# First copy of the transposed keys ahead of the query exp on ACT, slot operations behind the query sum on DVE, in a three-layer fused kernel

## The chip, the cores and the metric

One core of one Trainium2 chip. The time is the device time of one execution in microseconds (us); less is better. Engines: PE (TensorE, matmul), DVE (VectorE), ACT (ScalarE), POOL (GpSimd), SP (SyncE, which issues most DMAs).

## The reference

Input x: 8 batches of 32 x 32 tokens with 128 channels. Three layers, each added to its input:

```python
# 1: self-attention over the 1024 tokens of a batch, 16-channel keys and queries
q, k, v = xf @ Wq + bq, xf @ Wk + bk, xf @ Wv + bv
x = gamma * (softmax(k q^T) @ v) + x
# 2: linear attention on layernorm(x), 8 heads of 16 channels (x reshaped to n, 128, 1024)
K = softmax over positions of (Wk x + bk);  Q = softmax over a head's 16 channels of (Wq x + bq)
t = t + Wr (context^T Q) + br,  context = K V^T per head
# 3: 8 experts, top 1, on layernorm(t); capacity 1280 tokens an expert
idx = argmax(softmax(h @ gate_w + gate_b)); pos = running count of the token within its expert
y = relu(x w1[idx] + b1) w2[idx] + b2, times the probability, 0 where pos >= capacity
t = t + y
```

## The kernel before, in words

The batches go through a software pipeline written out by hand. Each engine has its own program in the same order of turns, `turn(a, c, d, f)`: in one turn batch a is in layer 1 (steps `a_...`), batch c = a - 1 in layer 2 (`b_...`), batch d = a - 2 in layer 3's gating and scatter (`c_...`), and f = a + 1 has its queries and keys prepared. Turns 3 to 6 are a hardware loop; the others are written out. The turn with a = None, c = 7, d = 6 is marked `front_starts`, the one with only d = 7 `front_ends`; both already hold work of the first expert groups (`x_transpose`, `up`, `hidden`, `down`, `add_bias`, `clean`). After them comes the expert part: groups of 256 slots of one expert, each loaded by SP from `slot_dram`, transposed, multiplied twice on PE, cleaned on DVE and stored by SP to `y_dram`; POOL gathers the rows back.

Engines run their instructions strictly in the order written and meet only at semaphores. The order within a turn around the change:

- PE: query, value and key products (L636, L643, L627), two score products of batch a, `b_keys_t` (eight transposes of k_exp in two halves, L651, each half behind one half of the key exp), `b_context` (L659, behind `kt_done` and `vals_done`), two score products, `b_mix` (L671, behind `ctx_done`), `b_queries_t` in two halves (L666, behind q_soft, and for the second half `mix_done`), `b_out` (L676) between the last score products (L600). The next turn begins with the weighted sums (L615).
- ACT: `b_key_exp` (two halves), `b_query_exp`, `b_key_t` 0 and 1 (copies of the transposed keys, L908), then exps of batch a, `b_query_t`.
- DVE: `b_query` and `b_query_max`, `b_key_max` (L1248), then of the gating `c_position` (pos_sel L1372), `c_rows`, `c_weight`, `c_slot` (kept L1378, slot0, slot_rel L1381, slot_all, slot_i), then `b_query_sum` (sum over the exp and its reciprocal, L1268, L1271), `b_key_sum`, `b_context` (key reciprocal, ctx_m L1281) and `b_mix`.
- POOL: `b_query_sub` (q_sub, behind the query maximum), `b_query_soft` (q_soft in two halves, L1074, behind the query sum's reciprocal), then the scatters of batch d (`c_scatter`, L1086, behind `slot_ready`), with `a_bias` and the second rstd between them.

SP is not told of by the change; its queue holds the loads of x ahead, then the weights and the loads and stores of the groups.

Of the kernel before, what the change touches and what calls it, by code (L numbers as in the profile page):

```python
# [129 lines left out]
def program(nc, xt, x, const, l0_wqk, l0_bqk, l0_wv, l0_bv, gamma, l1_wk, l1_wqv, l1_wr, bk, bq, bv, br,  # L130
            gate_w, gate_b, w1, b1, w2, b2, out):
    ctx = ExitStack()
    with ctx:
# [303 lines left out]
        with nc.Block() as block:  # L437
# [404 lines left out]
            def _(act):  # L842
# [101 lines left out]
                def hidden(s, e):  # L944
                    act.wait_ge(up_psum, number(s, e) + 1)
                    past(act, down_psum, number(s, e) - 1)
                    for f in range(FT):
                        last = nc.scalar.activation(hid[odd(s, e)][:, f, :], S[odd(s, e)][:, f * GROUP * P:(f + 1) * GROUP * P],  # L948
                                                    ACT.Relu, bias=b1s[:, e, f:f + 1])
                    last.then_inc(hid_done, 1)  # L950

                def weigh(s, e):
                    act.wait_ge(y_summed, number(s, e) + 1)
                    past(act, y_stored[odd(s, e)], 16 * halved(s, e))
                    for t in range(GROUP):
                        last = nc.scalar.activation(y_sb[odd(s, e)][:, t * C:(t + 1) * C], y_sum[odd(s, e)][:, t * C:(t + 1) * C],  # L956
                                                    ACT.Identity, scale=slots_of(s, e)[0][:, t, C:C + 1])
                    last.then_inc(y_weighted, 1)

                def turn(a, c, d, f):  # L960
                    def A(step, *n):
                        if a is not None:
                            step(a, *n)

                    def B(step, *n):
                        if c is not None:
                            step(c, *n)

                    def D(step, *n):
                        if d is not None:  # L970
                            step(d, *n)


                    front_starts, front_ends = a is None and c is not None, a is None and c is None
                    A(a_stack)
                    D(c_normalize)
                    D(c_normed_t, 0)
                    D(c_normed_t, 1)
                    A(a_values)
                    B(b_normalize)  # L980
                    A(a_shift)
                    if front_ends:
                        hidden(2, 0)
                        weigh(1, 0)
                    D(c_gate_exp)
                    if front_ends:
                        weigh(2, 0)
                    B(b_values, 0)
                    A(a_exp, 0)
                    A(a_exp, 1)  # L990
                    if c is None and f is not None:
                        a_qk(f)
                    B(b_values, 1)
                    if front_starts:
                        x_transpose(0, 0)
                    B(b_key_exp)
                    B(b_query_exp)
                    B(b_key_t, 0)
                    B(b_key_t, 1)
                    if front_starts:  # L1000
                        act.wait_ge(first_w_loaded, 16 * 4)
                        hidden(0, 0)
                        x_transpose(1, 0)
                    A(a_exp, 2)
                    A(a_exp, 3)
                    if c is not None and f is not None:
                        a_qk(f)
                    B(b_query_t, 0)
                    A(a_exp, 4)
                    B(b_query_t, 1)  # L1010
                    if front_starts:
                        hidden(1, 0)
                        x_transpose(2, 0)
                        weigh(0, 0)
                    for u in range(5, R):
                        A(a_exp, u)
# [7 lines left out]
                def step(one, before, after):  # L1024
                    if after is not None:
                        x_transpose(*after)
                    hidden(*one)
                    if before is not None:
                        weigh(*before)
# [128 lines left out]
            def _(dve):  # L1158
# [316 lines left out]
                def turn(a, c, d, f):  # L1475

                    front_starts, front_ends = a is None and c is not None, a is None and c is None
                    links = {}
                    for batch_of, name, chain, per_batch in ((a, "score", score_chain, SCORE_CHAIN),
                                                             (f, "parts", parts_chain, PARTS_CHAIN),  # L1480
                                                             (c, "value", value_chain, VALUE_CHAIN),
                                                             (c, "key", key_chain, KEY_CHAIN),
                                                             (d, "gate", gate_chain, GATE_CHAIN)):
                        if batch_of is not None:
                            links[name] = (Chain(dve, chain, per_batch * batch_of), per_batch)

                    def A(step, *n):
                        if a is not None:
                            step(a, *n)

                    def B(step, *n):
                        if c is not None:
                            step(c, *n)

                    def D(step, *n):
                        if d is not None:
                            step(d, *n)

                    score, value, key, gate, parts = (links[name][0] if name in links else None
                                                      for name in ("score", "value", "key", "gate", "parts"))  # L1500
                    B(a_residual, 0, value)
                    B(b_moments, 0, value)
                    A(a_max, 0)
                    A(a_max, 1)
                    D(c_normalize)
                    A(a_max, 2)
                    B(a_residual, 1, value)
                    B(b_moments, 1, value)
                    A(a_max, 3)
                    A(a_max, 4)  # L1510
                    B(a_residual, 2, value)
                    B(b_moments, 2, value)
                    A(a_max, 5)
                    B(a_residual, 3, value)
                    B(b_moments, 3, value)
                    A(a_max, 6)
                    A(a_max, 7)
                    if a is not None:
                        B(b_normalize)
                    if front_ends:  # L1520
                        scatters_for_groups()
                        add_bias(1, 0)
                        clean(0, 0)
                    A(a_split, score)
                    D(c_logits, gate)
                    D(c_shift, gate)
                    if a is None:
                        B(b_normalize)
                    D(c_choose, gate)
                    for n in range(3):  # L1530
                        D(c_prefix, n, gate)
                    B(b_query, 0)
                    if front_ends:
                        add_bias(2, 0)
                    D(c_rank, gate)
                    B(b_query, 1)
                    B(b_query_max)
                    B(b_key_max, key)
                    D(c_position, gate)
                    D(c_rows)  # L1540
                    D(c_weight, gate)
                    D(c_slot, gate)
                    if front_ends:
                        clean(1, 0)
                        clean(2, 0)
                    B(b_query_sum, key)
                    B(b_key_sum, key)
                    B(b_context, key)
                    B(b_mix, key)
                    if f is not None:  # L1550
                        a_parts(f, parts)
                    elif a is not None:
                        sort_experts()
                    B(b_residual, key)
                    B(c_moments, key)
                    if front_starts:
                        dve.wait_ge(first_w_loaded, 16 * 4)
                        add_bias(0, 0)
                    for name, (link, per_batch) in links.items():
                        assert link.n == per_batch, (name, link.n)  # L1560
# [68 lines left out]
```

## Time and profile before

| | |
|---|---|
| runs | 557.2, 561.94, 561.52 us, median 561.52 |
| profiled execution | 563.0 us, span 561.2 us |
| mean granted PE clock | 0.957 |
| busy share of the span | PE 88%, weight loads 73%, DVE 67%, ACT 52%, POOL 41% |

The profile shows one execution. A row of the timeline is start, duration, engine, line and operation, output and inputs; in brackets how long the engine was idle before it and what released it. A row of the chain is start, duration, engine and line of one piece of the chain that ended last. Steady turns are 42 us long.

### The profile page before, as it was taken

The page shows a single profiled execution, that of the slowest core. Times are in us where ns is not written, and L with a number is a line of the kernel's source. Part 1 is how long each engine was busy: PE and PEld are TensorE (multiplying, and loading weights), DVE is VectorE, ACT ScalarE, POOL GpSimd, SP SyncE. Part 2 cuts the span into 40 slices and gives each one's busy share as a digit, 9 for nine tenths or more (in the row PEclk, how much of TensorE's full clock was granted, in tenths as well). Part 3 has the DMA queues.
Part 4 walks back from the last instruction along what each step waited for, and adds up shares of the span by engine and source line. Part 5 has one row for each costly group of instructions (what it writes and reads, how often), then busy time and mean ns, then how long its engine had stood idle before and what let it go on. Part 6 is the DMA issues. An engine that isn't in the chain of part 4 may idle for free.

```text
span 561.2 us, 11296 instructions
## 1 busy us (share of the span) xinstructions
PE 494.0 (88%) x3570; PEld 411.0 (73%) x3570; DVE 376.9 (67%) x1087; ACT 293.6 (52%) x603; POOL 228.9 (41%) x206
## 2 busy tenths in 40 slices
PE   1778899999989989989989989788899999889860
PEld 0327767967967967967967968767799999789850
DVE  2533848976976986986986976466647657674672
ACT  1252175375375375375385365256577665657540
POOL 5100123136236236236236245435230248845874
PEclk9858999999999999999999989799999999999995
DMA  4494200200200200200200106711332233443435
GB/s 148 157 429 213 76 2 1 66 10 20 89 8 19 87 7 19 88 5 19 89 5 21 53 5 171 207 33 44 87 91 72 87 99 99 146 126 96 147 125 188
DMA packets 29544, 48.45 MB, mean 86 GB/s; under 512 B 6592, under 2 KB 22720, under 8 KB 28992
## 3 DMA queue, kind: packets, MB, share of 16 engines
q1 hardware_dynamic: 24832, 37.44, 20.4%
q0 software_dynamic: 4672, 10.53, 6.2%
q8 instruction: 19, 0.31, 0.3%
q14 instruction: 21, 0.17, 0.1%
HBM read 23.63 MB, written 24.32 MB: 85 GB/s over the span
## 4 chain that ended last, share of the span: by engine, by line
PE 60%; DVE 12%; issue 7%; DMA 6%; POOL 6%; SPq 4%; ACT 3%; POOLq 0%; DVEq 0%; ACTq 0%
PE VV L615 19%; PE L L726 7%; PE SS L717 7%; PE SS L582 4%; PE SS L600 3%; DMA slot_dram<-rows,slot_i 3%; PE VV L636 3%; PE L L676 2%; DVE neg_max L1191 2%; PE VV L572 2%; PE L L627 2%; DVE probs L1466 2%; PE L L659 2%; PE L L688 2%; DVE k_max L1248 2%
## 5 line engine op out<-in xcount | busy, mean ns | idle before, releaser
L615 PEld LDWEIGHTS VV<-v,probs 128*128 128x128 f32 x1024 | 121.9, 193 | 7.9 <-issue 3.2
L615 PE MATMUL VV<-v,probs 128*128 128x129 f32 x1024 | 124.1, 277 | 0.0
L1086 POOL DMA_INDIRECT slot_dram<-rows,slot_i x56 | 56.8, 1015 | 73.0 <-DMA slot_dram<-rows,slot_i 68.9
L1191 DVE TENSOR_REDUCE neg_max<-SS 128x1 f32<-128x1024 f32 x64 | 75.4, 1212 | 13.8 <-PE SS L582 13.4
L717 PE MATMUL SS<-probs,w1s 128*128 128x256 f32 x320 | 76.1, 381 | 1.7 <-ACT probs L942 1.7
L726 PEld LDWEIGHTS L<-w2s,probs 128*128 128x128 f32 x592 | 71.8, 192 | 2.0
L726 PE MATMUL L<-w2s,probs 128*128 128x128 f32 x592 | 72.0, 275 | 0.0
L948 ACT ACTIVATE probs<-SS,b1s 128x256 f32<-128x256 f32 x160 | 62.8, 478 | 14.7 <-PE SS L717 14.2
L717 PEld LDWEIGHTS SS<-probs,w1s 128*128 128x128 f32 x320 | 57.7, 190 | 9.3 <-ACT probs L942 1.6
L878 ACT ACTIVATE probs<-SS 128x1024 f32<-128x1024 f32 x64 | 62.2, 1035 | 4.1 <-PE SS L600 4.1
L1457 DVE TENSOR_TENSOR probs<-L,b2s 128x256 f32<-128x256 f32 x37 | 15.7, 423 | 48.9 <-PE L L726 48.9
L1045 POOL TENSOR_SCALAR var_eps<-mv 128x8 f32<-128x8 f32 x16 | 4.0, 250 | 101.3 <-DVE mv L1226 95.6
L956 ACT ACTIVATE probs<-probs,xg 128x128 f32<-128x128 f32 x66 | 22.9, 396 | 37.6 <-DMA y_dram<-probs 26.8
L884 ACT ACTIVATE xn<-t_all,ln_bias,rstd 128x128 f32<-128x128 f32 (+1 forms) x64 | 25.5, 480 | 30.0 <-DVE ln_bias L1232 30.0
L600 PE MATMUL SS<-stacks 99*128 99x512 bf16 x128 | 38.5, 408 | 1.6 <-ACT probs L878 0.9
L582 PE MATMUL SS<-stacks 96*128 96x512 bf16 x128 | 36.6, 396 | 2.3 <-DVE neg_max L1191 2.1
L932 ACT ACTIVATE xnT<-L 128x512 f32<-128x512 f32 x16 | 9.4, 595 | 50.0 <-PE L L682 50.0
L1074 POOL TENSOR_TENSOR q_soft<-q_exp,q_sum 128x512 f32<-128x512 f32 x16 | 16.6, 1057 | 36.0 <-DVE q_sum L1271 36.0
L1128 POOL DMA_INDIRECT probs<-y_dram,slot_all x16 | 15.5, 969 | 33.5 <-issue 33.5
L1065 POOL TENSOR_TENSOR q_sub<-q,q_max 128x1024 f32<-128x1024 f32 x8 | 15.4, 1929 | 32.8 <-DVE q_max L1261 32.8
L1049 POOL TENSOR_TENSOR rstd<-var_eps,half 128x8 f32<-128x8 f32 x16 | 26.7, 1671 | 2.0
L600 PEld LDWEIGHTS SS<-stacks 99*128 99x128 bf16 x128 | 11.9, 101 | 21.0 <-ACT probs L878 13.6
(168 smaller groups left out, 888.2 us busy)
## 6 DMA issues: line engine op xcount, KB each, us to landing
y_dram<-t_all SPq DMA_DIRECT2D x2, 2592.0 KB, 24.9
y_dram<-probs SPq DMA_DIRECT2D x40, 128.0 KB, 1.9
xg<-slot_dram SPq DMA_DIRECT2D x33, 129.0 KB, 2.1
xT<-in_xt SPq DMA_DIRECT2D x8, 512.0 KB, 3.4
xb<-in_x SPq DMA_DIRECT2D x8, 512.0 KB, 3.3
slot_dram<-t_all SPq DMA_DIRECT2D x1, 2612.5 KB, 15.8
slot_dram<-t_all SPq DMA_DIRECT2D x1, 2612.0 KB, 10.0
w1s<-in_w SPq DMA_DIRECT2D x8, 256.0 KB, 2.7
```

The source lines that it names most:

```text
L582: last = pe.matmul(S[r % 2][:, h * 512:(h + 1) * 512], k_stack[0:STACK, r * P:(r + 1) * P], q_stack[0:STACK, h * 512:(h + 1) * 512], start ...
L600: last = pe.matmul(S[(u + 1) % 2][:, n * 512:(n + 1) * 512], q_stack[0:STACK + SHIFT, (j + n) * P:(j + n + 1) * P], k_stack[0:STACK + SHIF ...
L615: last = pe.matmul(V[w % 2][:, n * (C + 1):(n + 1) * (C + 1)], probs[:, j, (2 * w + n) * P:(2 * w + n + 1) * P], v1[:, j, :], start=(j == ...
L717: last = pe.matmul(S[odd(s, e)][:, f * GROUP * P:(f + 1) * GROUP * P], w1s[:, e, f * P:(f + 1) * P], xgT[odd(s, e)], start=True, stop=True)
L726: last = pe.matmul(down_bank(s, e)[:, t * P:(t + 1) * P], hid[odd(s, e)][:, f, t * P:(t + 1) * P], w2s[:, e, f, :], start=(f == 0), stop=( ...
L878: nc.scalar.activation(probs[:, j:j + 2, h * 512:(h + 1) * 512], S[(u + 1) % 2][:, :].rearrange("p (n i) -> p n i", n=2), ACT.Exp)\
L884: last = nc.scalar.activation(to[:, r, :], of(r), ACT.Identity, bias=ln_bias[n][:, r:r + 1], scale=rstd[n][:, r:r + 1])
L948: last = nc.scalar.activation(hid[odd(s, e)][:, f, :], S[odd(s, e)][:, f * GROUP * P:(f + 1) * GROUP * P], ACT.Relu, bias=b1s[:, e, f:f + 1])
L956: last = nc.scalar.activation(y_sb[odd(s, e)][:, t * C:(t + 1) * C], y_sum[odd(s, e)][:, t * C:(t + 1) * C], ACT.Identity, scale=slots_of( ...
L1049: nc.gpsimd.tensor_tensor(rstd[n][:, :], var_eps[n][:, :], half[:, :], ALU.pow).then_inc(rstd_ready[n], 1)
L1086: pool.indirect_dma_start(slot_dram, bass.IndirectOffsetOnAxis(ap=slot, axis=0), rows_of(d)[:, r, :], None)\
L1191: v.tensor_reduce(neg_max[:, r:r + 1], S[r % 2][:, :], AX.X, ALU.max, negate=True)\
```

## The change

Two moves, no instruction added or taken away. On ACT the first of the two copies of the transposed keys comes directly behind the key exp, the query exp behind it, then the second copy. On DVE the slot operations of batch d come behind query sum and key sum; in the turn `front_ends` they so come behind the two cleans as well.

```diff
@@ ACT, turn
                     B(b_key_exp)
+                    B(b_key_t, 0)
                     B(b_query_exp)
-                    B(b_key_t, 0)
                     B(b_key_t, 1)
@@ DVE, turn
                     D(c_weight, gate)
-                    D(c_slot, gate)
                     if front_ends:
                         clean(1, 0)
                         clean(2, 0)
                     B(b_query_sum, key)
                     B(b_key_sum, key)
+                    D(c_slot, gate)
                     B(b_context, key)
                     B(b_mix, key)
```

## Rows read from the trace of the kernel before

**Rows 1.** The page, part 4: share of the chain by engine.
```profile
PE 60%; DVE 12%; issue 7%; DMA 6%; POOL 6%; SPq 4%; ACT 3%; POOLq 0%; DVEq 0%; ACTq 0%
```
**Rows 2.** The chain in order of time, 196 to 240 us (c = 3).
```profile
213.46 2.03 PE VV L615 x16
```
**Rows 3.** Timeline of all engines, 196 to 216 us (c = 3).
```profile
201.69 1.93 POOL L1065 TENSOR_TENSOR q_sub<-q,q_max 128x1024 f32<-128x1024 f32 x1 [2.77 <-DVE q_max L1261]
...
203.05 0.64 DVE L1372 TENSOR_TENSOR pos_sel<-pos_e,one_hot 128x64 f32<-128x64 f32 x1
...
204.20 1.12 PE L651 MATMUL L<-cst,k_exp 128*128 128x128 f32 x8
...
204.51 1.05 ACT L914 ACTIVATE q_exp<-q_sub 128x1024 f32<-128x1024 f32 x1
...
205.02 0.17 DVE L1378 TENSOR_SCALAR kept<-pos 128x8 f32<-128x8 f32 x1
...
205.30 0.23 DVE L1381 SCALAR_TENSOR_TENSOR slot_rel<-slot,cst,kept 128x8 f32<-128x8 f32 x1
...
205.46 1.08 ACT L908 ACTIVATE kT<-L 128x512 f32<-128x512 f32 x2
...
205.93 1.21 DVE L1268 TENSOR_REDUCE q_sum<-q_exp 128x64 f32<-128x1024 f32 x1
...
206.20 2.02 PE L659 MATMUL L<-kT,vals 128*128 128x128 f32 x16 [0.87 <-ACT kT L908]
...
207.17 0.55 DVE L1271 RECIPROCAL q_sum<-q_sum 128x64 f32<-128x64 f32 x1
...
207.89 2.08 POOL L1074 TENSOR_TENSOR q_soft<-q_exp,q_sum 128x512 f32<-128x512 f32 x2 [4.27 <-DVE q_sum L1271]
...
208.26 0.29 DVE L1281 TENSOR_TENSOR ctx_m<-L,cst 128x128 f32<-128x128 f32 x1 [0.31 <-PE L L659]
...
209.15 0.60 PE L666 MATMUL L<-cst,q_soft 128*128 128x128 f32 x4
```
**Rows 4.** Line L1372, whole run: count, durations in ns min/median/max, first and last start.
```profile
L1372 DVE TENSOR_TENSOR pos_sel<-pos_e,one_hot x8: 215/399/642, 119.2 to 394.4; 128x64 f32<-128x64 f32 x8
```
**Rows 5.** Line L1466, whole run, the same columns.
```profile
L1466 DVE TENSOR_SCALAR probs<-probs x40: 270/284/3100, 386.2 to 546.5; 128x256 f32<-128x256 f32 x40
```
**Rows 6.** Timeline of all engines, 468.5 to 474 us.
```profile
469.28 0.95 POOL L1128 DMA_INDIRECT probs<-y_dram,slot_all  x1 [0.30 <-issue]
...
469.68 3.10 DVE L1466 TENSOR_SCALAR probs<-probs 128x256 f32<-128x256 f32 x1
...
470.25 2.36 POOL L1140 TENSOR_TENSOR t_all<-t_all,probs 128x1024 f32<-128x1024 f32 x1
```
**Rows 7.** Timeline of all engines, 325 to 366 us (c = 6).
```profile
331.69 3.65 PE L659 MATMUL L<-kT,vals 128*128 128x128 f32 x16 [0.87 <-ACT kT L908]
...
333.06 2.07 POOL L1074 TENSOR_TENSOR q_soft<-q_exp,q_sum 128x512 f32<-128x512 f32 x2 [4.24 <-DVE q_sum L1271]
...
335.38 0.29 DVE L1281 TENSOR_TENSOR ctx_m<-L,cst 128x128 f32<-128x128 f32 x1 [2.27 <-PE L L659]
```
**Rows 8.** Timeline of all engines, 366 to 412 us (c = 7).
```profile
370.99 1.07 ACT L914 ACTIVATE q_exp<-q_sub 128x1024 f32<-128x1024 f32 x1
...
372.36 1.08 ACT L908 ACTIVATE kT<-L 128x512 f32<-128x512 f32 x2 [0.30 <-PE L L651]
...
373.98 2.07 POOL L1074 TENSOR_TENSOR q_soft<-q_exp,q_sum 128x512 f32<-128x512 f32 x2 [5.01 <-DVE q_sum L1271]
...
375.16 0.29 DVE L1281 TENSOR_TENSOR ctx_m<-L,cst 128x128 f32<-128x128 f32 x1 [1.04 <-PE L L659]
...
384.51 0.17 DVE L1232 SCALAR_TENSOR_TENSOR ln_bias<-mv,rstd 128x8 f32<-128x8 f32 x1 [1.30 <-POOL rstd L1049]
```
**Rows 9.** Windows of PE, c = 6: window, length, PE busy, granted clock, DMA share, GB/s.
```profile
332.00:333.00 1.00, 1.00 (x6) 0.50 0.00 0
```
**Rows 10.** Windows of PE, expert part.
```profile
476.00:478.00 2.00, 0.68 (x7) 1.00 0.43 106
```

## The prediction

> **What bounds the kernel now.** I read the page's chain shares first: TensorE (PE) carries 60% of the chain that ended last, DVE 12% [rows 1]. So the kernel is a PE program with places where PE waits, and an edit of ACT's and DVE's order matters only there. Next I read the chain in order of time over one steady turn, the one in which batch 3 is in its attention part (c = 3, turn a = 4), and then the timeline of all engines over the same stretch. From the next turn's first weighted sum at 213.46 on [rows 2] the chain lies on PE almost without a break, and ahead of it, back to the query transposes (first half 209.15 [rows 3]), on PE with short waits. Before that the chain runs through DVE: key maximum, gating and slot operations in DVE's order, query sum at 205.93, reciprocal at 207.17, then POOL's two q_soft multiplications from 207.89 (2.08 together) and so into the transposes [rows 3]. In this order the slot block (five instructions, 205.02 to 205.93, 0.91 us) stands ahead of the query sum. The query exp on ACT was over at 205.56 (204.51 + 1.05), so DVE came to the query sum 0.37 us after its data. A second strand nearly ties: key exp, eight key transposes on PE (204.20), two kT copies on ACT (205.46, 1.08 together), context product on PE (206.20), ctx_m on DVE (208.26), mix [rows 3]. Both strands end in the query transposes and the output product: whatever delays the later one delays PE and, as the rest of the turn is PE in its own order, the whole turn.
>
> **ACT: first kT copy ahead of the query exp.** Nothing is added; two instructions change places. The copy needs the first four key transposes. Four transposes take 0.60 (the query's), so with the first of them at 204.20 the copy can start at about 204.83 [rows 3]. ACT is free for the query exp at 204.51, so it idles 0.3 and then spends half of the two copies' 1.08, about 0.5, before the exp: 205.3 to 206.36 instead of 204.51 to 205.56, 0.8 later. The second copy comes at 206.26, 0.3 later than now; the first is 0.6 earlier. The context product starts earlier and then waits for the second half, ending at about 208.0 instead of 208.22: at most 0.25 gained on that strand. The query sum starts at 206.40, 0.47 later than now, even with the slot block out of its way. That part alone loses.
>
> **DVE: the slot block behind query sum and key sum.** Query sum 206.40 to 207.61, reciprocal to 208.19, POOL's q_soft (0.17 behind the reciprocal, as now) from 208.36 to 210.44. The key sum comes at 208.1, the block at 208.25. Queued behind the block on DVE are the key reciprocal and ctx_m, which PE (mix, then the query transposes behind it in its queue) waits for. Without any hindrance the block takes its 0.91, the key reciprocal 0.2, and ctx_m starts at 209.35, 1.09 later than now.
>
> But the block now runs beside POOL, where it did not before. What the trace shows of DVE beside POOL's two-input instructions: pos_sel, a DVE instruction with two inputs in SBUF, started at 203.05 and took 0.64 against a least of 0.215; it ended at 203.69, as POOL's q_sub (201.69 + 1.93 = 203.62) let go [rows 3, 4]. Clean's first instruction L1466, 0.284 in the median, took 3.10 at 469.68 and ended at 472.78, just after POOL's add (470.25 + 2.36 = 472.61) [rows 5, 6]. The block's second and third instructions are of pos_sel's sort (rank_w and pos, slot0 and kept, all in SBUF). ctx_m, which reads PSUM and SBUF, took 0.29 beside q_soft [rows 3] and is not held up itself; it is held up by its place in DVE's queue. Two q_soft instructions follow each other without a gap. L1466 at 469.68 began while POOL issued an indirect DMA (469.28 to 470.23) and did not get in before the add that followed at once [rows 6]; I take it that slot_rel does not get in between the two q_soft either and goes on at 210.44. Then 0.08 to its end, 0.40 for the two slot writes (slot_rel now ends at 205.53, the next instruction starts at 205.93), 0.2 for the key reciprocal: ctx_m at 211.12, 2.86 later than now. PE now comes to the mix product about 0.16 later than ctx_m would let it, so the turn is **2.7 us** longer.
>
> The Trainium skill, SBUF — State Buffer, section "Who interferes with whom", says that a DVE instruction with two SBUF inputs contends with a GpSimd instruction that reads SBUF, that the first to issue keeps the port pair for its whole instruction, and that the other blocks fully. The trace's pos_sel agrees (0.64 against 0.215). Read strictly ("for the whole instruction"), the lock comes free between the two q_soft, which is the second rival below.
>
> **The turns.** c = 1 to 5 have all of this: 5 x 2.7 = 13.5. c = 0 has no slot block; there only the exp's 0.8 delay counts, bounds 0 and 0.8, taken 0.4. In c = 6 PE ran the context product at the lower of its two clocks (3.65 against 2.02) and ctx_m came only at 335.38 [rows 3, 7]. q_soft's end, 335.13 now, moves by some 0.6 (between 0.47 and 0.8) to 335.7, and ctx_m to 336.4: 1.0. In c = 7 the first expert group's product stands ahead of the key transposes on PE: kT could start only at 372.36, while the exp started at 370.99 [rows 8]. Behind the copy it starts at 372.84, 1.85 later; q_soft (373.98, 2.07 for two) ends at 377.90, ctx_m comes at 378.58 instead of 375.16: 3.4. This delay goes through residual, moments and POOL's rstd to the ln_bias for which DVE waits at 384.51 [rows 8], and everything of the last batch, the first group's clean, its store and the loads behind it on SP's queue follow that: 3.4 late into the expert part.
>
> **What I cost at nothing.** POOL's first scatter of a batch stands behind q_soft on POOL; it now waits up to 0.6 more for the slots. POOL has idle time between scatters, so inside the loop that is covered by the longer turn; in c = 7 the delay is in the 3.4. In the last turn the slots of batch 7 come behind two cleans, ten instructions; L1466's median of 0.284 [rows 5] makes 3 us of them, and the wider ones take longer, so some 4 us; the scatters ahead hide part of it, and the groups that need this batch are loaded only late in the expert part. If that cover is gone, it costs up to 4 us at one place.
>
> **PE's clock.** A PE pause of some 2.2 us arises in each turn ahead of the mix product. In c = 6 the granted clock fell to 0.50 [rows 9] after two shorter pauses with sparse work between; the price there was 3.65 - 2.02 = 1.63. In the expert part PE was busy 0.68 of 2.00 us and the clock stayed at 1.00 [rows 10]. Bounds: 0 and five times 1.63, 8.2; I take two turns, 3.3.
>
> **The sum.** 13.5 + 0.4 + 1.0 + 3.4 + 3.3 = 21.6, made against the profiled execution: 563.0 becomes 584.6. The runs' median is 561.52, so the forecast is 583. The shown runs lie between 557.2 and 561.94; 1% is about what can be told from no change.
>
> **Rivals.**
> 1. *The slot block is not held up* (its instructions have eight elements a row and might slip in). Then ctx_m is 1.09 late, a turn 0.95: 4.75; c = 0 0.4; c = 6 nothing (PE set ctx_m there); c = 7 1.85 through POOL: 7.0, that is 568.5. Against it: pos_sel is small too (64 a row) and waited.
> 2. *slot_rel gets in between the two q_soft.* It ends at 209.5, ctx_m comes at 210.1, 1.85 late, a turn 1.7: 8.5 + 0.4 + 0.1 + 2.4 = 11.4, 573. It needs the two slot writes, with one SBUF tensor each, to run beside the second q_soft; L1466, also with one, did not run beside the add [rows 6].
> 3. *Not slower: the query sum gains what left its path.* Its price is the 0.37 us of DVE lateness in the loop turns: 5 x 0.37 = 1.9, 560. It decides this way only if the query exp ends no more than 0.37 later than now and the block fits ahead of ctx_m; it has 0.3 us there (between key reciprocal and 208.26) and needs 0.91, and the exp is 0.8 later. Little speaks for it.
>
> **Chances and range.** Forecast (held up until q_soft's end, with or without the clock) 0.63, with its own range 580 to 588; rival 1 0.15; rival 2 0.15; rival 3 0.05; the rest, slower still, 0.02. The range goes from rival 1 to the forecast with the clock lost in all turns: 568 to 589. Slower by over 1%: forecast, rival 2 and half of rival 1 or a little more, 0.87. Within 1%: what is left of rival 1 and part of rival 3, 0.10. Faster 0.03.
>
> **What would show it.** In the changed profile: query exp in the loop turns some 0.8 after the key exp's end and behind one kT copy; query sum starting with the exp's end, no longer with the slots' end; slot_rel or slot0 lengthened from 0.23 to about 2 us beside q_soft; ctx_m with no wait for PE ahead of it and some 2.9 us later against the key maximum; turns of 44.7 instead of 42.0; c = 7's ln_bias 3.4 later against its key maximum. The prediction is wrong if slot_rel keeps its 0.23, if ctx_m still waits for PE, or if a turn grows by less than 1.5.

## The result and the profile after

| | before | changed |
|---|---|---|
| median of 4 runs each (us) | 560.34 (557.2 to 561.94) | 579.51 (577.63 to 581.77) |
| profiled execution, span | 563.0, 561.2 | 577.63, 575.8 |

The ratio is 1.0346, 95% interval 1.0313 to 1.0378: some 19 us slower. 583 was forecast, range 568 to 589.

The first fence is the timeline of the changed kernel, all engines, in the steady turn c = 3 (start, duration, engine, line, output and inputs, and in brackets the idle time ahead with its releaser). To compare with [rows 3], count from the key maximum, which began at 201.60 before and at 203.14 here.

```profile
203.14 1.23 DVE L1248 TENSOR_REDUCE k_max<-L 128x1 f32<-128x1024 f32 x1
...
206.38 0.60 ACT L908 ACTIVATE kT<-L 128x512 f32<-128x512 f32 x1 [0.23 <-PE L L651]
206.87 1.05 ACT L914 ACTIVATE q_exp<-q_sub 128x1024 f32<-128x1024 f32 x1
...
207.95 1.22 DVE L1268 TENSOR_REDUCE q_sum<-q_exp 128x64 f32<-128x1024 f32 x1 [1.43 <-ACT q_exp L914]
...
209.76 0.16 DVE L1379 SCALAR_TENSOR_TENSOR slot<-rank_w,pos 128x8 f32<-128x8 f32 x1
209.92 2.07 POOL L1074 TENSOR_TENSOR q_soft<-q_exp,q_sum 128x512 f32<-128x512 f32 x2 [4.77 <-DVE q_sum L1271]
209.95 1.05 DVE L1381 SCALAR_TENSOR_TENSOR slot_rel<-slot,cst,kept 128x8 f32<-128x8 f32 x1
...
211.13 0.89 DVE L1383 TENSOR_SCALAR slot_all<-slot_rel,cst 128x8 f32 x1
211.94 0.22 DVE L1385 TENSOR_SCALAR slot_i<-slot_rel,cst 128x8 int32<-128x8 f32 x1
...
212.14 0.27 DVE L1281 TENSOR_TENSOR ctx_m<-L,cst 128x128 f32<-128x128 f32 x1
...
212.46 0.49 PE L671 MATMUL L<-wr,ctx_m 128*128 128x128 f32 x2 [1.57 <-DVE ctx_m L1281]
...
217.08 2.05 PE L615 MATMUL VV<-v,probs 128*128 128x129 f32 x16
```

Query exp: 3.73 us behind the key maximum, 2.91 before. Query sum 4.81 (4.33). slot_rel began 0.03 behind q_soft and took 1.05 instead of 0.23, slot_all 0.89. ctx_m has no idle bracket any more (before it waited 0.31 for PE): it ran when DVE came to it, at 9.00 instead of 6.66. The mix product on PE in its turn waited 1.57 for ctx_m. The turn is 44.02 long, 41.93 before.

The whole between key maxima, before and after: the turn begun by c = 0 41.49 to 41.82, those by c = 1 to 5 209.31 to 220.69 in sum (growing 2.11, 2.12, 2.09, 2.94, 2.12), c = 6 40.92 to 43.09; from c = 7's key maximum to the end of the span 193.14 to 196.92. That makes 0.33 + 11.38 + 2.17 + 3.78 = 17.7. The part ahead of c = 0 was 3.0 shorter in the changed kernel's profile (73.27 against 76.29); in the profiles of the nine kernels below it ends between 73.7 and 76.2, so it scatters from one execution to the next. 17.7 less these 3.0 is, but for rounding, the spans' difference of 14.6.

In c = 7 the exp stands behind a copy that PE lets go late (the same columns; answers to [rows 8]):

```profile
383.21 0.60 ACT L908 ACTIVATE kT<-L 128x512 f32<-128x512 f32 x1 [1.25 <-PE L L651]
383.71 1.05 ACT L914 ACTIVATE q_exp<-q_sub 128x1024 f32<-128x1024 f32 x1
...
386.67 2.07 POOL L1074 TENSOR_TENSOR q_soft<-q_exp,q_sum 128x512 f32<-128x512 f32 x2 [6.31 <-DVE q_sum L1271]
...
388.89 0.27 DVE L1281 TENSOR_TENSOR ctx_m<-L,cst 128x128 f32<-128x128 f32 x1
...
399.44 0.17 DVE L1232 SCALAR_TENSOR_TENSOR ln_bias<-mv,rstd 128x8 f32<-128x8 f32 x1 [1.29 <-POOL rstd L1049]
```

With the key maximum at 378.87 (368.01 before), exp 4.84 instead of 2.98, ctx_m 10.02 instead of 7.15, ln_bias 20.57 instead of 16.50.

### The profile page after: what moved, and what is told of

It is laid out like the page before. It is cut to its first block, busy times and chain, and to the rows that moved or that the text cites. A ratio compares the mean times of both kernels' runs of the same rounds, so it can differ in the third digit from the quotient of the medians.

```text
span 575.8 us, 11296 instructions
## 1 busy us (share of the span) xinstructions
PE 498.0 (86%) x3570; PEld 410.9 (71%) x3570; DVE 383.0 (67%) x1087; ACT 294.4 (51%) x603; POOL 229.9 (40%) x206
## 4 chain that ended last, share of the span: by engine, by line
PE 64%; DVE 13%; DMA 6%; issue 5%; POOL 4%; ACT 4%; SPq 3%; POOLq 0%; DVEq 0%; ACTq 0%
PE VV L615 18%; PE SS L717 9%; PE L L726 8%; PE SS L582 4%; PE SS L600 3%; DMA slot_dram<-rows,slot_i 3%; PE VV L636 3%; PE L L676 3%; PE VV L643 3%; DVE neg_max L1191 2%; PE L L627 2%; PE VV L572 2%; PE L L688 2%; DVE probs L1466 2%; DVE q_sum L1268 2%
## 5 line engine op out<-in xcount | busy, mean ns | idle before, releaser
L615 PEld LDWEIGHTS VV<-v,probs 128*128 128x128 f32 x1024 | 123.4, 195 | 7.6 <-issue 2.8
L615 PE MATMUL VV<-v,probs 128*128 128x129 f32 x1024 | 125.5, 280 | 0.0
```

The costliest lines, as they stand in the source:

```text
L615: last = pe.matmul(V[w % 2][:, n * (C + 1):(n + 1) * (C + 1)], probs[:, j, (2 * w + n) * P:(2 * w + n + 1) * P], v1[:, j, :], start=(j == ...
```

## The experiments

The theory: what costs is the slot block beside POOL's q_soft, held up by its operands, with ctx_m behind it in DVE's queue; the late exp adds to it. The rivals: the late exp is all of it; or the block counts by its own length, in queue order. All ratios are against the kernel before in runs on the same chip.

**1. ACT's move alone.**

```diff
-                    B(b_query_exp)
                     B(b_key_t, 0)
+                    B(b_query_exp)
```

> Only the first kT copy ahead of the query exp; the slot operations stay ahead of the query sum. Theory (the loss is mostly the slot block held up beside POOL's q_soft, with ctx_m queued behind it on DVE): query exp about 0.8 us later against the key maximum in the loop turns, query sum 0.5 later, ctx_m unchanged or 0.1 earlier, a turn 0.45 longer; c = 7 1.85 longer. In all 4 to 5 us slower than before. Rival (the delayed query exp is the loss): 15 us or more slower, as much as the whole change.

568.11 us, ratio 1.0100 (1.0042 to 1.0158). Timeline, c = 3:

```profile
202.62 1.23 DVE L1248 TENSOR_REDUCE k_max<-L 128x1 f32<-128x1024 f32 x1
...
206.36 1.05 ACT L914 ACTIVATE q_exp<-q_sub 128x1024 f32<-128x1024 f32 x1
...
207.44 1.22 DVE L1268 TENSOR_REDUCE q_sum<-q_exp 128x64 f32<-128x1024 f32 x1 [0.40 <-ACT q_exp L914]
...
209.38 0.27 DVE L1281 TENSOR_TENSOR ctx_m<-L,cst 128x128 f32<-128x128 f32 x1
```

Exp 0.82 later, query sum 0.48 later and now waiting for the exp, ctx_m 0.1 later (not earlier: DVE comes to it late), the turn 42.34, 0.41 longer. The earlier first copy brings nothing. The move is a loss by itself, but by the ratio 5.6 of 19 us (4 to 5 were expected): the first rival falls.

**2. DVE's move alone.** ACT as before, the slot operations where the change has them.

> Only the slot operations behind query sum and key sum; ACT as before. Theory: query sum 0.34 us earlier against the key maximum, slot_rel and slot_all held up beside q_soft to about 1 us each, ctx_m 1.5 later than before, loop turns 1.35 longer, c = 7 1.0; in all 7 to 9 us slower. Rival (the instructions count by their own length, in the order of DVE's queue): slot_rel stays at 0.23, ctx_m at most 0.2 later, in all between no change and 1 us slower.

571.17 us, ratio 1.0170 (1.0121 to 1.0218). Timeline, c = 3:

```profile
203.25 1.22 DVE L1248 TENSOR_REDUCE k_max<-L 128x1 f32<-128x1024 f32 x1
...
207.24 1.22 DVE L1268 TENSOR_REDUCE q_sum<-q_exp 128x64 f32<-128x1024 f32 x1 [0.61 <-ACT q_exp L914]
209.21 2.08 POOL L1074 TENSOR_TENSOR q_soft<-q_exp,q_sum 128x512 f32<-128x512 f32 x2 [3.96 <-DVE q_sum L1271]
209.24 1.05 DVE L1381 SCALAR_TENSOR_TENSOR slot_rel<-slot,cst,kept 128x8 f32<-128x8 f32 x1
210.42 0.90 DVE L1383 TENSOR_SCALAR slot_all<-slot_rel,cst 128x8 f32 x1
211.43 0.27 DVE L1281 TENSOR_TENSOR ctx_m<-L,cst 128x128 f32<-128x128 f32 x1
```

The query sum does come 0.34 earlier, as the move intends by its place, and still ctx_m comes at 8.18, 1.52 later, and the turn is 43.20, 1.27 longer. The block held up costs more than the query sum gains; the second rival falls.

Of the 9.5 us in all (7 to 9 were expected), 3.2 are by the profile in c = 6, which the expectation left out: the turn is 44.09 instead of 40.92, though ctx_m comes 0.06 earlier there. POOL's scatters wait for the late slots, and the last of them before the second rstd ends 4.0 us behind the moments that this rstd needs; DVE waits for it:

```profile
368.19 0.17 DVE L1232 SCALAR_TENSOR_TENSOR ln_bias<-mv,rstd 128x8 f32<-128x8 f32 x1 [3.08 <-POOL rstd L1049]
```

The two moves alone sum to 2.7%, together they cost 3.5%. The turn c = 3 shows one reason: 0.41 + 1.27 = 1.68, together 2.09. Alone, ACT's move costs only 0.41 in c = 3, where DVE came to the query sum 0.34 late anyway; with ctx_m queued behind the block and q_soft, the exp's 0.82 counts in full (ctx_m 9.00 against 8.18, turn 44.02 against 43.20). DVE's lateness is not the whole reason: in c = 1 the query sum was not late before (3.99 behind the key maximum), and yet the moves cost 0.36 and 1.21 alone and 2.11 together. There mix ended 0.15 behind q_soft in the kernel before, and the transposes need both. In c = 7 ctx_m is 0.72 and 1.04 later alone, 2.87 together. By the profiles the turns c = 1 to 5 cost 2.9 more together than the two sums (0.85 of it the clock in c = 4, see below) and the stretch from c = 7 on 1.4 more, but c = 6 costs 1.39 and 3.17 alone and only 2.17 together.

**3. Slot operations behind mix, ACT as before** (in c = 7 at their old place).

```diff
                     D(c_weight, gate)
-                    D(c_slot, gate)
+                    if a is None:
+                        D(c_slot, gate)
...
                     B(b_mix, key)
+                    if a is not None:
+                        D(c_slot, gate)
```

> ACT as before; the slot operations behind mix, out of the way of query sum and of ctx_m, in the turns that have a batch in layer 1 (in the turn where the first expert group starts, at their old place). Theory: query sum 0.34 us earlier, the second half of the query transposes up to 0.17 earlier (then mix holds them), a loop turn 0.1 to 0.3 shorter, in all 0.5 to 1.5 us faster than before, hard to tell from no change. Rival (the block costs wherever it stands on DVE): as slow as the second kernel, 1 us slower or more.

563.28 us, ratio 1.0024 (0.9987 to 1.0061): no difference to be told. The loop turns are as before (41.92 in c = 3). The query sum is 0.34 earlier, but mix comes at 7.84 behind the key maximum in both kernels, and the second query transposes wait for it:

```profile
208.61 0.35 DVE L1287 SCALAR_TENSOR_TENSOR mix<-L,k_sum,mix_bias 128x128 f32<-128x128 f32 x1 [0.90 <-PE L L671]
...
209.11 0.63 PE L666 MATMUL L<-cst,q_soft 128*128 128x128 f32 x4 [0.20 <-DVE mix L1287]
```

The block costs nothing in the loop; what the query strand gained, the context strand took, and the 0.1 to 0.3 expected of a turn did not come.

**4. The changed kernel with the slot operations behind mix.**

```diff
                     B(b_key_sum, key)
-                    D(c_slot, gate)
                     B(b_context, key)
                     B(b_mix, key)
+                    D(c_slot, gate)
```

> The changed kernel with one thing more: the slot operations behind mix instead of ahead of the key reciprocal and ctx_m. Theory (ctx_m's place behind the held-up block makes the loss): ctx_m back to about 6.6 us behind the key maximum, slot_rel held up or not, the loop turns 0.45 longer than before, c = 7 about 2; in all 4 to 6 us slower than before, so some 14 of the change's 19 us given back. Rival (the late query exp and what comes of it on POOL is the loss): 15 us or more slower still.

568.92 us, ratio 1.0134 (1.0084 to 1.0184): 2.1 points of the change's 3.5 given back. Timeline, c = 3 (key maximum at 200.12):

```profile
206.88 0.27 DVE L1281 TENSOR_TENSOR ctx_m<-L,cst 128x128 f32<-128x128 f32 x1
206.90 2.07 POOL L1074 TENSOR_TENSOR q_soft<-q_exp,q_sum 128x512 f32<-128x512 f32 x2 [4.77 <-DVE q_sum L1271]
...
209.10 0.23 DVE L1381 SCALAR_TENSOR_TENSOR slot_rel<-slot,cst,kept 128x8 f32<-128x8 f32 x1
```

ctx_m at 6.76, slot_rel 0.23 once q_soft is over, the turn 42.33 as in the first kernel. So in the loop the loss of DVE's move is its place ahead of ctx_m and beside q_soft. The 7.5 us in all are 1.5 above the upper end of what I expected. The excess lies behind c = 7's key maximum (5.5 longer than before, 2.1 in experiment 1): the scatters wait for the slots, and the third now ends 2.1 us behind the moments and holds POOL's rstd up, and the exp comes at 5.57 instead of experiment 1's 4.84, as PE waited for a load of the first expert group ahead of the key transposes.

**5 to 7. Five instructions of one kind beside q_soft.** In the kernel before, behind the key sum, in the turns with slot operations; results unused.

```diff
                     B(b_key_sum, key)
+                    if c is not None and d is not None:
+                        for m in range(5):
+                            v.tensor_reduce(spare_cols[:, m, :], cst[:, 64 * m:64 * m + 64].rearrange("p (r e) -> p r e", r=R), AX.X, ALU.add)
...
+                            v.tensor_tensor(spare_cols[:, m, :], cst[:, 64 * m:64 * m + R], cst[:, 64 * m + R:64 * m + 2 * R], ALU.add)
...
+                            v.tensor_scalar(spare_cols[:, m, :], cst[:, 64 * m:64 * m + R], 1.0, None, ALU.add)
                     B(b_context, key)
```

> The kernel before, with five additional reductions of constants (one input in SBUF, 64 elements a row each, some 0.22 us) behind the key sum, where the change puts the slot operations, in the turns that have those; their results are not used. Theory (an instruction is held up beside q_soft by its operands): none of the five is longer than 0.25, ctx_m 0.7 to 0.8 us later, loop turns 0.5 to 0.7 longer, in all 3 to 4 us slower. Rival (DVE as a whole is slowed beside POOL): the five take a microsecond and more each, 8 us or more slower.

> The same with five additions of two constants (two inputs in SBUF, 8 elements a row, some 0.16 us each when alone) in place of the five reductions; results not used. Theory: the one that meets q_soft's start is held up by about 1 us, and the next one by the second q_soft too, ctx_m 1.5 to 2 us later, loop turns 1.3 to 1.9 longer, in all 8 to 11 us slower, though the five are shorter than the five reductions. If the five that follow each other all get in between the two q_soft: ctx_m 0.9 later, 4 to 5 us slower, and then what held slot_all up is its late start or its kind. Rival (no hold-up by operands): less than the five reductions cost, 2 us or less.

> The kernel before, with five additions of an immediate to a constant (one input in SBUF, 8 elements a row, slot_all's kind) at the same place as the five reductions and the five two-input additions; results not used. Theory (slot_all is held up by its kind, as the clean's tensor_scalar beside POOL's add is): one of the five waits for the first q_soft's end, ctx_m 0.4 to 0.7 us later as with the two-input additions, 2 to 4 us slower. Rival (an instruction with one small input is free, and slot_all waits for something else): ctx_m unchanged as with the five reductions, within 1 us of before.

560.3 us, 0.9968 (0.9944 to 0.9992); 564.41 us, 1.0042 (1.0018 to 1.0066); 562.81 us, 1.0014 (0.9986 to 1.0042). Timelines, c = 3, reductions first, then two-input additions, then one-input additions (x5: five in one row with their whole time):

```profile
205.48 0.71 DVE L1551 TENSOR_REDUCE spare_cols<-cst 128x8 f32<-128x64 f32 x5
205.72 2.08 POOL L1075 TENSOR_TENSOR q_soft<-q_exp,q_sum 128x512 f32<-128x512 f32 x2 [4.27 <-DVE q_sum L1272]
...
206.19 0.27 DVE L1282 TENSOR_TENSOR ctx_m<-L,cst 128x128 f32<-128x128 f32 x1
```
```profile
205.62 1.34 DVE L1551 TENSOR_TENSOR spare_cols<-cst 128x8 f32<-128x8 f32 x5
205.85 2.10 POOL L1075 TENSOR_TENSOR q_soft<-q_exp,q_sum 128x512 f32<-128x512 f32 x2 [4.27 <-DVE q_sum L1272]
...
206.96 0.27 DVE L1282 TENSOR_TENSOR ctx_m<-L,cst 128x128 f32<-128x128 f32 x1
```
```profile
207.28 1.32 DVE L1551 TENSOR_SCALAR spare_cols<-cst 128x8 f32<-128x8 f32 x5
207.51 2.08 POOL L1075 TENSOR_TENSOR q_soft<-q_exp,q_sum 128x512 f32<-128x512 f32 x2 [4.27 <-DVE q_sum L1272]
...
208.59 0.27 DVE L1282 TENSOR_TENSOR ctx_m<-L,cst 128x128 f32<-128x128 f32 x1
```

The reductions, with eight times the elements, take 0.71 and end in the middle of the first q_soft. Both kinds of addition take over 1.3 and end with it (205.62 + 1.34 = 206.96, q_soft's first half 205.85 + 1.08): four of the five took 0.16 or 0.17 each, and the fifth, the only one that began behind q_soft's start, 1.03. So it is not DVE as a whole that slows beside POOL, but instructions by their kind and operands: two inputs in SBUF, or tensor_scalar on one input of eight elements a row. ctx_m is 0.05, 0.67 and 0.65 later than the 6.66 of before. I had taken the reductions to add up (each takes 0.21, but they overlap, one beginning every 0.13; most of that fits into DVE's idle time, and the turn is 41.97), and the hold to go on through both q_soft. In c = 3 no addition was left when the fifth came free. Only in c = 1 and c = 7 was the fourth the one held, and there the fifth began 0.07 to 0.09 before the fourth had ended and took 0.15 or 0.16: it got in between the two q_soft.

The times tell less than the rows. The two-input additions cost some 2.4 us, where 8 to 11, or 4 to 5 if all got in between, were expected and their rival allowed 2; the one-input additions are within the 1 us that their rival allowed. What speaks against both rivals is ctx_m's place, later by 0.67 and 0.65. The ratios are in the order of ctx_m, but the reductions' ratio below 1 has no turn in its profile that would show it (292.41 between the first and the last key maximum, 291.72 before): I don't call it a gain.

**8 and 9. A search for a faster version.** The third kernel, and on ACT:

```diff
-                    B(b_query_t, 0)
                     A(a_exp, 4)
+                    B(b_query_t, 0)
```

> The slot operations behind mix as in the third kernel, and on ACT the fifth exp of batch a ahead of the first copy of the transposed queries, so that the score products behind it on PE don't wait for copy and exp in turn. Theory (what bounds the stretch once the slot block is out of it is mix, then the copy and exp on ACT): seventh score product about 0.3 to 0.5 us earlier, loop turns 0.3 to 0.5 shorter, 2 to 3 us faster than before. Rival (the output product needs the copy and comes as much later): no change within 1 us, or up to 1 us slower.

562.86 us, ratio 1.0028 (1.0008 to 1.0049): a little slower, where 2 to 3 us faster were expected. The turns of c = 2 to 4 are 41.68, 0.26 shorter, but that of c = 6 is 44.48 against 40.92. There POOL waited for the slots (POOL's timeline, c = 6):

```profile
336.80 1.00 POOL L1086 DMA_INDIRECT slot_dram<-rows,slot_i  x1 [3.45 <-DVE slot_i L1385]
```

The same with the slot operations of c = 6 at their old place:

> As the eighth kernel (slot operations behind mix, fifth exp ahead of the first query copy), but in the turns c = 6 and c = 7, where POOL's scatters set the pace, the slot operations stay at their old place. Theory: the loop turns keep the 0.27 us each that the eighth kernel showed and the first scatter of c = 6 no longer waits for the slots; 1 to 2 us faster than before, at the edge of what can be told. Rival (what the loop turns gain is lost between c = 6 and the expert part whatever stands there): no change.

561.23 us, ratio 1.0000 (0.9976 to 1.0023). c = 6 is back at 40.87 and the turns of c = 2 to 4 keep 41.68 (c = 5, 41.62, was 41.60 before), but c = 1's is 42.30 against 41.88, as it was 42.21 in the eighth kernel. POOL's rows show where: the first scatter of c = 1 waits for the slots, the second waits 3.04 for the first to land (1.59 before), and the first rstd behind them comes 2.3 later against the key maximum, ln_bias 1.2. Why the scatter landed later stays open. What is left is too small to tell. No version tried beats the kernel before.

## Why the prediction was right, and the steps that were not

- *The exp behind one copy.* Forecast 0.8 later and the query sum 0.47 later; measured 0.82 and 0.48. In c = 7 1.85 later was forecast, 1.86 measured.
- *The context strand gains at most 0.25.* In experiment 1 ctx_m was 0.1 later. The sign was wrong, without weight.
- *The block is held up beside q_soft.* Right for slot_rel (1.05). The Trainium skill, SBUF — State Buffer, section "Who interferes with whom", also says that tensor_scalar can contend for the pair, where its operands allow a mode that uses both ports, and that tensor_reduce never does on this chip; experiments 5 and 7 agree (0.71 and 1.32 us for five).
- *slot_rel does not get in between the two q_soft.* **This step failed.** It ended at 211.00, when the first q_soft was over, and slot_all, which starts 0.13 behind it, was caught by the second (0.89). The block so ended with q_soft almost as forecast, but with only slot_i left to do: ctx_m followed q_soft's end (211.99) by 0.15, not by the 0.68 summed up. The term of 2.7 for a loop turn measures 2.1, the 13.5 for five turns 11.4, and that holds what the clock took in one of them. The row that had spoken for this step, L1466 [rows 6], had an indirect DMA as its first neighbour, not a two-input instruction. Rival 2 had the first half of this right and its second half wrong: the slot writes did not run beside the second q_soft, so the time did not stay at its 573.
- *c = 0, 6 and 7.* 0.4, 1.0 and 3.4 forecast; 0.33, 2.17 and 3.78 measured. In c = 6 the path was wrong: ctx_m is only 0.57 later there, and most of what the turn grew by comes with the scatters, **a term put at nothing**. The first one waits 1.13 for slot_i, and the one that stands ahead of the second rstd ends at 368.74, so that rstd's first instruction begins 2.1 behind the moments (366.67 to 368.77); before, it began 0.1 behind them. Experiment 2, with ctx_m 0.06 earlier and the turn 3.17 longer, shows that this path alone can make such a loss. The scatters follow q_soft as well as the slots, and how much is due to each stays open: in experiment 1, with the slots at their old place, that rstd begins 4.0 behind the moments and the turn is 1.39 longer, with ctx_m 1.67 earlier. In c = 7 the sum was near by luck: ctx_m is 2.87 later, not 3.4, and the rest of ln_bias's 4.07 is the clock (next point). The two cleans ahead of the last slots, put at nothing too, add nothing that shows: the end is 3.78 later, no more than ln_bias.
- *The clock.* 3.3 for two loop turns; it fell in one of the five, c = 4, whose turn is 0.85 longer than its neighbours, not 1.63. PE's granted clock (window, length, busy, clock; 0.50 is the lower of its two levels, 1.2 of 2.4 GHz), the pause in c = 4 and what followed, and last the clock in c = 7 with two rows of PE's timeline there:

```profile
255.00:256.00 1.00, 0.00 (x0) 1.00 0.00 0
256.00:257.00 1.00, 0.52 (x3) 0.85 0.00 0
257.00:258.00 1.00, 1.00 (x7) 0.50 0.00 0
...
390.00:391.00 1.00, 1.00 (x6) 0.50 0.00 0
```
```profile
389.21 0.49 PE L671 MATMUL L<-wr,ctx_m 128*128 128x128 f32 x2 [2.69 <-DVE ctx_m L1281]
...
391.11 2.99 PE L676 MATMUL L<-qT,mix 128*128 128x512 f32 x4
```

  In the other four loop turns the same pause left it at 1.00; why it fell in that one, no run shows. The loop's term was taken too large, and c = 7, where the clock fell behind PE's wait of 2.69 for ctx_m, was left out: the output product took 2.99 there instead of 1.95, and ln_bias came 1.2 later than ctx_m's delay alone would make it.
- *Rival 1* (not held up, 568.5) is refuted by slot_rel's row and by experiments 2, 6 and 7; *rival 3* by experiment 2: the query sum's gain was there (0.34) and was worth nothing, as experiment 3 shows with the block out of every way. Its price was read too high as well: DVE came to the query sum late by 0.34 in c = 3 to 5, but by 0.15 in c = 2 and not at all in c = 1.

Together: 21.6 forecast; 17.7 from the first key maximum on in the profiles, 14.6 between their spans, 19.2 between the medians. The mechanism was right in the main, but that the medians come this near is in part luck: without the clock the loop turns were taken 3.0 too large and the clock in them 2.4, c = 6 was taken 1.2 too small, and the stretch ahead of the first key maximum, where nothing was changed, differs by up to 3 us from one execution to the next.

## What to carry to other kernels

An instruction that moves in an in-order queue takes a new neighbour on another engine: before moving small DVE work off one strand, look which POOL instructions will run beside it, what it reads, and who is queued behind it. Follow the moved results too: in c = 6 late slots held up POOL's scatters, and experiments 8 and 9, which differ in the slots' place there alone, put that at 3.6 us. Two strands that nearly tie gave no gain when one of them was shortened (experiment 3), and a delay that is partly hidden alone can count in full beside another (c = 3: 0.41 and 1.27 alone, 2.09 together). Ask of each move which late arrival it takes away and which wait it meets there.

## What the runs showed of the hardware beyond the forecast

A DVE instruction that waits for POOL's first of two q_soft gets in between them, and the two together still take 2.07 to 2.10. The next DVE instruction gets in with it only if it begins before that one has ended: in experiments 6 and 7 the fifth addition of c = 1 and c = 7 did (0.07 to 0.09 before), and took 0.15 or 0.16; slot_all of the changed kernel, 0.13 behind slot_rel's end in c = 3 and 0.04 in c = 1 and c = 7, waited (0.89 to 0.98). And instructions of eight elements a row are held up for what is left of POOL's instruction: the fifth one-input addition in c = 3 took 1.03, the four ahead of it 0.16 or 0.17 each, as kept did with POOL idle (0.17 [rows 3]). This does not hold for every tensor_scalar: k_bias, with one element a row, took 0.27 beside q_sub (202.86 to 203.13 in the kernel before, where q_sub ran until 203.62), and 0.27 in c = 0 and c = 7 as well, where POOL was idle.
